# Adjacency masks as signs in 8-bit floats on ScalarE, degree sums on GpSimd, the scale's bound from row sums of |x|, and x in five chunks

**Profile.** How to read it: one execution, slowest core, us unless ns; L and a number is a source line. 1 busy time by engine, 2 the same in 40 slices (tenths; PEclk the granted TensorE clock), 3 DMA queues, 4 the chain that set the end, 5 groups by cost and what they waited for, 6 DMA issues and landing times.

```text
span 289.1 us, 3957 instructions
## 1 busy us (share of the span) xinstructions
PE 262.5 (91%) x1236; PEld 135.5 (47%) x1236; DVE 230.2 (80%) x298; ACT 56.8 (20%) x103; POOL 33.9 (12%) x34
## 2 busy tenths in 40 slices
PE   6499999999999999999999999999999999999100
PEld 6388886444444444444444444444444444444000
DVE  1558999999999877777677777777776789999884
ACT  2123396001010000000011000000000200164662
POOL 0000000003113110111332221111112100010000
PEclk9899999999999999999999999999999999999855
DMA  6999995999999999999999999999999940024455
GB/s 179 322 345 350 343 321 120 225 270 309 313 322 324 319 323 321 326 321 322 320 322 321 316 319 316 318 319 317 316 316 318 319 125 0 1 73 109 108 146 145
DMA packets 21802, 76.03 MB, mean 263 GB/s; under 512 B 2848, under 2 KB 3360, under 8 KB 21792
## 3 DMA queue, kind: packets, MB, share of 16 engines
q1 hardware_dynamic: 11728, 40.05, 46.4%
q10 hardware_dynamic: 10064, 35.85, 40.5%
HBM read 71.70 MB, written 4.19 MB: 262 GB/s over the span
## 4 chain that ended last, share of the span: by engine, by line
PE 66%; DVE 14%; DMA 11%; issue 5%; ACTq 1%; DVEq 1%; ACT 0%
PE agg L543 55%; PE h_ps L509 9%; DMA adj_f<-in_adj_dram 8%; DMA x_sb<-in_x_dram 4%; PE xT_ps L498 2%; DVE g_sb L415 2%; DVE stats L403 2%; DVE mask L288 2%; DVE deg L390 2%; DVE parts L331 1%; DVE mv L407 1%; DVE maskT L296 1%; DVE g_sb L427 1%; DVE newton L442 1%; DVE rstd L445 1%
## 5 line engine op out<-in xcount | busy, mean ns | idle before, releaser
L543 PE MATMUL agg<-parts,maskT 128*128 128x512 f16 x1024 | 221.4, 379 | 0.2 <-DVE maskT L296 0.2
L543 PEld LDWEIGHTS agg<-parts,maskT 128*128 128x128 fp8e5 x1024 | 100.1, 98 | 121.2 <-DVE maskT L296 0.7
L288 DVE TENSOR_SCALAR mask<-adj_f 128x4096 uint8<-128x4096 f32 x32 | 76.7, 2397 | 34.4 <-DMA adj_f<-in_adj_dram 34.4
L187 POOL TENSOR_TENSOR g_sb<-hilo 128x256 f32 x28 | 33.2, 1184 | 223.3 <-ACT hilo L228 147.6
L296 DVE STREAM_TRANSPOSE maskT<-mask 128x1024 uint32<-128x1024 uint32 x32 | 39.9, 1245 | 3.0
L307 DVE TENSOR_TENSOR deg_acc<-deg_acc,maskT 128x2048 uint16<-128x2048 uint16 x32 | 39.8, 1245 | 1.1
L228 ACT COPY hilo<-agg 128x512 f32<-128x512 f32 x24 | 14.0, 584 | 133.9 <-PE agg L543 124.2
L509 PE MATMUL h_ps<-maskT 128*128 128x256 f32 x128 | 31.2, 389 | 0.3 <-ACT maskT L209 0.3
L509 PEld LDWEIGHTS h_ps<-maskT 128*128 128x128 f32 x128 | 24.0, 197 | 3.3 <-DMA maskT<-in_L_gnn_b_dram 0.5
L234 ACT ACTIVATE g_sb<-g_sb,shift,rstd 128x256 f32<-128x256 f32 x31 | 16.0, 588 | 4.8 <-DVE shift L453 4.8
L318 DVE TENSOR_TENSOR g_sb<-h_ps,maskT 128x512 f32<-128x512 f32 x16 | 11.0, 685 | 4.6 <-PE h_ps L509 4.5
(11 more groups left out here) (40 smaller groups left out, 31.8 us busy)
## 6 DMA issues: line engine op xcount, KB each, us to landing
adj_f<-in_adj_dram SPq DMA_DIRECT2D x64, 512.0 KB, 19.8
adj_f<-in_adj_dram ACTq DMA_DIRECT2D x64, 512.0 KB, 18.6
out_dram<-g_sb SPq DMA_DIRECT2D x28, 128.0 KB, 2.0
x_sb<-in_x_dram SPq DMA_DIRECT2D x2, 512.0 KB, 12.2
x_sb<-in_x_dram ACTq DMA_DIRECT2D x2, 512.0 KB, 11.6
x_sb<-in_x_dram ACTq DMA_DIRECT2D x2, 384.0 KB, 8.9
x_sb<-in_x_dram SPq DMA_DIRECT2D x2, 384.0 KB, 8.9
out_dram<-g_sb SPq DMA_DIRECT2D x4, 96.0 KB, 1.9
```

What stands on the lines that cost most here:

```text
L187: nc.gpsimd.tensor_tensor(g_sb[:, bass.ds(2 * i + j, 1), :], hilo[:, j:j + 1, 0:F], hilo[:, j:j + 1, F:2 * F], ALU.add).then_inc(g_ready, 1)
L288: nc.vector.tensor_scalar(mask8[:], adj_f[:, r % STAGE], 0.0, float(MARK), ALU.not_equal, ALU.mult).then_inc(mask_made, 1)
L543: last = nc.tensor.matmul(agg[:, r % BANKS, :], words[:, k % WORD::WORD], parts[:, k, :], start=(k == 0), stop=(k == T - 1))
```

**Old kernel.**

| what | value |
|---|---|
| median of three runs | 295.3 us |
| profiled execution: span | 289.1 us |
| PE busy | 262.5 us (91%) |
| DVE busy | 230.2 us (80%) |
| ACT busy | 56.8 us (20%) |
| POOL busy | 33.9 us (12%) |
| read from HBM, written | 71.70 MB, 4.19 MB |
| mean DMA rate over the span | 263 GB/s |

**Computes.**

```python
A = (adj != 0).astype(float32)
hidden = x @ W + b
deg = sum(A, axis=0)
out = layernorm(x + A @ hidden / deg[:, None])   # over the last axis, eps 1e-5
```

**Modification.**

- A slab's mask is made by ScalarE as Sign of the fp32 entries, written as an 8-bit float, and VectorE keeps one bit of each byte with a bitwise AND on 32-bit words. The first three slabs are still made by VectorE alone, among the pairs 8, 11 and 14. The byte mask has two buffers in place of one.
- The degree sums move to GpSimd, as 32-bit integer adds of 1024 words a slab. The result copy hilo has one buffer in place of two.
- The scale's bound is taken from sums of |x|, with Abs and an accumulated output on ScalarE, in place of the largest |x| on VectorE; the factor F falls away. The scale is made at pair 6 in place of 8, and the splits start at pair 7 in place of 9.
- x comes in chunks of 1, 1, 2, 2 and 2 groups (a group is four row tiles) in place of 1, 3 and 4. Both halves of the load of slab t + 4 go out once the mask of slab t is made; on ScalarE that is after the sign of slab t, which stands behind the copy of result t - 8.

```diff
-X_CHUNKS = (1, 3, 4)
-TURN, SPREAD, SPLIT = 7, 8, 9
-MASK_AT, TURN_AT = 7, 8
-LOAD_AT = (1, 3, 5, 7)
+X_CHUNKS = (1, 1, 2, 2, 2)
+TURN, SPREAD, SPLIT = 5, 6, 7
+SUM_AT = (0, 0, 1, 2, 3, 3, 4, 4)
+LOAD_AT = (0, 1, 2, 3)
+MASK_AT = {8: 0, 11: 1, 14: 2}
+BY_VECTOR = len(MASK_AT)
...
     for u in range(SPLIT, PAIRS):
+        if u in MASK_AT:
+            if k <= u - 1:
+                split_after[u].append(k)
+                k += 1
+            continue
         while k <= u - 1 and len(split_after[u]) < 2:
...
+        def wait_stage(queue, t):
+            if t < BY_VECTOR:
+                queue.wait_ge(mask_made, t + 1)
+            else:
+                queue.wait_ge(mask_signed, t + 1 - BY_VECTOR)
...
+            for t in range(STAGE, T):
+                wait_stage(sp, t - STAGE)
+                load_adj(sp, t // WORD, t % WORD, (0, 1))
...
+            def count_edges(t, r):
+                pool.wait_ge(maskT_ready, t + 1)
+                nc.gpsimd.tensor_tensor(deg_acc[:], deg_acc[:], maskT[:, r], ALU.add).then_inc(deg_added, 1)
...
+            def add_halves(t):
+                pool.wait_ge(agg_copied, t + 1)
...
+            with pool.Fori(0, T // RING - 1) as i:
+                for r in range(RING):
+                    add_halves(RING * i + r)
+                    pool.wait_ge(deg_added, RING * i + (r + RING))
+                    count_edges(RING * i + (r + RING), r)
...
+            def sum_x(m):
+                act.wait_ge(x_landed[x_chunk_of(m)], 16 * QUADS)
+                if m > 0:
+                    act.wait_ge(x_summed, m)
+                nc.scalar.activation(x_abs.rearrange("p (t f) -> p t f", t=WORD), x_sb[:, WORD * m:WORD * (m + 1), :],
+                                     ACT.Abs, accum_out=x_sum[:, m:m + 1]).then_inc(x_summed, 1)
...
+            def sign_slab(t):
+                if t >= BY_VECTOR:
+                    act.wait_ge(adj_landed[t % STAGE], 16 * QUADS * (t // STAGE + 1))
+                    act.wait_ge(maskT_ready, t - 1)
+                    nc.scalar.activation(mask8[:, t % 2].bitcast(F8), adj_f[:, t % STAGE], ACT.Sign,
+                                         saturate=False).then_inc(mask_signed, 1)
+                if t + STAGE < T:
+                    wait_stage(act, t)
+                    load_adj(act, (t + STAGE) // WORD, (t + STAGE) % WORD, (2, 3))
...
+            for t in range(RING):
+                sign_slab(t)
+            for t in range(RING, T):
+                copy_aggregate(t - RING)
+                sign_slab(t)
...
+            def mask_bytes(t):
+                if t < BY_VECTOR:
...
+                    nc.vector.tensor_scalar(mask8[:, t % 2], adj_f[:, t % STAGE], 0.0, float(MARK), ALU.not_equal,
+                                            ALU.mult).then_inc(mask_made, 1)
+                else:
+                    words = mask8[:, t % 2].bitcast(U32)
+                    dve.wait_ge(mask_signed, t + 1 - BY_VECTOR)
+                    nc.vector.tensor_scalar(words, words, MARK * 0x01010101, None,
+                                            ALU.bitwise_and).then_inc(mask_made, 1)
...
-            def count_edges(t, r, first):
...
-                nc.vector.tensor_tensor(deg_acc[:].bitcast(U16), deg_acc[:].bitcast(U16),
-                                        maskT[:, r].bitcast(U16), ALU.add).then_inc(deg_added, 1)
...
-            def max_x(m):
...
-                    nc.vector.scalar_tensor_tensor(out=unscale, in0=lead, scalar=float(F), in1=b_max, op0=ALU.mult,
+                    nc.vector.scalar_tensor_tensor(out=unscale, in0=lead, scalar=1.0, in1=b_max, op0=ALU.mult,
```

More of the change, by code:

```diff
@@ L27 @@
 BANKS = 4
-X_CHUNKS = (1, 3, 4)
-TURN, SPREAD, SPLIT = 7, 8, 9
-MASK_AT, TURN_AT = 7, 8
-LOAD_AT = (1, 3, 5, 7)
+X_CHUNKS = (1, 1, 2, 2, 2)
[4 more added lines that the diff above has]
+BY_VECTOR = len(MASK_AT)
+COPY_AT = (1, 3)
 EPS = 1e-5
@@ L83, in build @@
         adj_f = sb("adj_f", [P, STAGE, QUADS, QC], F32)
-        mask8 = sb("mask8", [P, QUADS, QC], U8)
+        mask8 = sb("mask8", [P, 2, QUADS, QC], U8)
         maskT = sb("maskT", [P, RING, GROUPS, P], U32)
-        hilo = sb("hilo", [P, 2, 2 * F], F32)
+        hilo = sb("hilo", [P, 2 * F], F32)
         deg_acc = sb("deg_acc", [P, GROUPS, P], U32)
@@ L96, in build @@
         inv_deg = sb("inv_deg", [P, T], F32)
-        x_max = sb("x_max", [P, GROUPS], F32)
+        x_sum = sb("x_sum", [P, GROUPS], F32)
         col = sb("col", [P, 12], F32)
@@ L105, in build @@
         xT_sb = early[:, 1024:2048].rearrange("p (k j n) -> p k j n", k=2, j=2 * KC)
+        x_abs = parts[:, T - 2:T].rearrange("p t f -> p (t f)")
         part_max, all_max, both_max = col[:, 0:2], col[:, 2:4], col[:, 4:6]
@@ L116, in build @@
         xT_ready, xT_copied = sem("xT_ready"), sem("xT_copied")
-        h_ready, h_biased, x_maxed = sem("h_ready"), sem("h_biased"), sem("x_maxed")
+        h_ready, h_biased, x_summed = sem("h_ready"), sem("h_biased"), sem("x_summed")
         max_step, max_turned, max_spread = sem("max_step"), sem("max_turned"), sem("max_spread")
@@ L120, in build @@
         hi_ready, lo_ready = sem("hi_ready"), sem("lo_ready")
-        mask_made, maskT_ready, deg_added = sem("mask_made"), sem("maskT_ready"), sem("deg_added")
+        mask_signed, mask_made = sem("mask_signed"), sem("mask_made")
+        maskT_ready, deg_added = sem("maskT_ready"), sem("deg_added")
         agg_full, agg_copied, g_ready = sem("agg_full"), sem("agg_copied"), sem("g_ready")
-        deg_step = sem("deg_step")
+        deg_step, deg_zero = sem("deg_step"), sem("deg_zero")
         hi_added = sem("hi_added")
@@ L182, in _ @@
                                     pattern=[[-1, P]], channel_multiplier=1).then_inc(ident_ready, 1)
[L184 to L188, removed]
+            nc.gpsimd.memset(deg_acc[:], 0).then_inc(deg_zero, 1)
+            pool.wait_ge(deg_zero, 1)
+            def count_edges(t, r):
+                pool.wait_ge(maskT_ready, t + 1)
+                nc.gpsimd.tensor_tensor(deg_acc[:], deg_acc[:], maskT[:, r], ALU.add).then_inc(deg_added, 1)
+            halves = hilo[:].rearrange("p (k f) -> p k f", k=2)
+            def add_halves(t):
+                pool.wait_ge(agg_copied, t + 1)
+                nc.gpsimd.tensor_tensor(g_sb[:, bass.ds(t, 1), :], halves[:, 0:1, :], halves[:, 1:2, :],
+                                        ALU.add).then_inc(g_ready, 1)
+            count_edges(0, 0)
+            for t in range(1, RING):
+                pool.wait_ge(deg_added, t)
+                count_edges(t, t)
+            with pool.Fori(0, T // RING - 1) as i:
[3 more added lines that the diff above has]
+                    count_edges(RING * i + (r + RING), r)
+            for t in range(T - RING, T - WORD):
+                add_halves(t)
         @block.scalar
@@ L193, in _ @@
             act.dma_start(b_sb, b.rearrange("(a f) -> a f", a=1).broadcast_to([P, F])).then_inc(w_landed, 16)
-            load_x(act, 1, (2, 3))
+            for c in range(1, len(X_CHUNKS)):
+                load_x(act, c, (2, 3))
             act.wait_ge(zeros_ready, 1)
             nc.scalar.copy(warm, eps)
+            def sum_x(m):
[4 more added lines that the diff above has]
+                                     ACT.Abs, accum_out=x_sum[:, m:m + 1]).then_inc(x_summed, 1)
             def split_hi(u):
@@ L209, in _, with copy_aggregate @@
                 nc.scalar.copy(xT_sb[:, u % 2], xT_ps[:, u % 2]).then_inc(xT_copied, 1)
-                if u + 2 < len(X_CHUNKS):
-                    load_x(act, u + 2, (2, 3))
                 if u in LOAD_AT:
                     load_adj(act, 0, LOAD_AT.index(u), (2, 3))
-                if u == SPLIT + 1:
+                for m in range(GROUPS):
+                    if SUM_AT[m] == u:
+                        sum_x(m)
+                if u == SPLIT:
                     act.wait_ge(scale_ready, 1)
-                for k in split_after[max(u - 1, 0)]:
+                for k in split_after[u]:
                     split_hi(k)
-            for k in split_after[PAIRS - 1] + split_after[PAIRS]:
+            for k in split_after[PAIRS]:
                 split_hi(k)
[L220 to L224, removed]
+            def sign_slab(t):
[7 more added lines that the diff above has]
+                    load_adj(act, (t + STAGE) // WORD, (t + STAGE) % WORD, (2, 3))
+            def copy_aggregate(t):
                 act.wait_ge(agg_full, t + 1)
-                act.wait_ge(g_ready, t - 1)
-                nc.scalar.copy(hilo[:, k % 2], agg[:, k]).then_inc(agg_copied, 1)
+                if t >= 1:
+                    act.wait_ge(g_ready, t)
+                nc.scalar.copy(hilo[:], agg[:, t % BANKS]).then_inc(agg_copied, 1)
             def normalise(m):
@@ L242, in root @@
                                      bias=eps).then_inc(std_ready, 1)
[L244 to L255, removed]
+            for t in range(RING):
[3 more added lines that the diff above has]
+                sign_slab(t)
```

(45 more changed lines are left out.)

**After the run.** The kernel now needs 9.0% more time.

The changed kernel takes 315.84 us, the median of four runs (310.41 to 321.57), beside 290.96 us for the kernel before (286.45 to 296.1): slower by some 25 us. Executions of either kernel fall into faster and slower ones, and the ratio compares the faster alone (310.41 and 314.07 us against 286.45 and 286.61): 1.090, 95% interval 1.075 to 1.105.

A forecast was written before the change was run, and what follows sets the result against it. The last adj slab's landing was taken to bound the kernel: 6 to 7 us off, about 3 back, 1 to 2 off for buffers drained sooner, making 5 us; predicted 289.5 us, from 281 to 297.

The forecast's parts named there:

- That the last adj landing sets the end: Chain of waits: the last adj transfer, then mask, transpose and count, leads to the degree sum at 241.55 us.
- That mask and count work taken off VectorE is worth nothing in the stream: Between 70 and 230 us, with DMA engines full: 76.7 us of masks and the counts gain nothing by themselves.
- this stall: Between 42 and 55 us only 163 GB/s flow, staging buffers being full: 6.4 us lost, 5 to 7 to win.
- That the stream keeps its 319 GB/s: Adj loads between 70 and 230 us: DMA engines full at 319 GB/s, the rate used to size the stall.
- One more mask before the splits end uses that up, so TensorE's second slab starts near 54.55 us: Front: smaller x chunks start pairs 3 to 4 us sooner; one more mask uses that up, leaving TensorE as before.
- The price behind the last landing: After the last adj slab: slower sign and GpSimd count give back 3 us, the AND 0.5 to 1.
- The strongest way to the other side: GpSimd's adds outrun a slab's 6.5 us or hold VectorE's splits; count lags. Slower by over 2%: chance 0.14.
- the forecast's 303 us: Kernel time, about 303 us, if GpSimd's adds outrun a slab or hold VectorE's splits and the count lags.

**Why the prediction was wrong.**

The changed kernel was forecast at 289.5 us, 5.8 us under the 295.3 us of the kernel before, and measured 315.84 us beside 290.96 us for the kernel before, 9% slower. The main cause is that ScalarE's halves of three slabs were asked for late and behind SyncE's: with that alone put right the kernel took 291.7 us. The steps in turn:

- **That the last adj landing sets the end: right.** The degree sum waits for it, and the end stands 47 us behind the degree sum before and after the change, whatever else moved. Before, the degree sum started at 241.55 us; in the changed kernel it started at 272.81 us in the first profile and at 260.68 and 267.57 us in two more.
- **That mask and count work taken off VectorE is worth nothing in the stream: right.** With all masks put back on VectorE and nothing else the kernel took 311.48 us, and with the counts put back 311.33 us, beside 309.42 us for the changed kernel in the same group.
- **"With three masks made among the pairs, SyncE's halves of slabs 4 to 6 can start during the product with W, and this stall mostly goes": the step that failed.** It took 5 to 7 us off the last landing for this, on one half of each slab, and left out the other. ScalarE's halves stand behind all its splits in program order: before the change they went out at 48.4, 53.2 and 59.2 us, the second and third together with SyncE's; after it all three went out from 59.9 us on, SyncE's at 37.3, 47.7 and 58.0 us. The bytes that SyncE fetched alone were of no use until ScalarE's had come. The stall moved and did not go: 213 GB/s in place of 163 between 42 and 55 us, but 48 in place of 242 between 55 and 60 us, and by 70 us 1.9 MB less had been moved than before, some 6 us lost in place of 5 to 7 won.
- **The main cause of the slower time is this late and lopsided issue.** With nothing changed but ScalarE's loads for slabs 4, 5 and 6 issued among the pairs, the kernel took 291.7 us beside 292.54 us for the kernel before and 309.42 us for the changed kernel. In the first profile the degree sum came 31.3 us late: some 6 us are the bytes missing at 70 us, 3.4 us the longer chain behind the last landing, and the rest, near 22 us, a slower stream; in the quickest profile (260.68 us) that rest is some 10 us. So the late issue costs in two ways. First, half-slabs that travel alone travel slowly: 212 to 221 GB/s between 60 and 70 us with the DMA engines counted busy, against 296 GB/s in the kernel before. Second, the stream behind is slower, as the next point says.
- **That the stream keeps its 319 GB/s, which the sum took for granted: wrong.** It stays slower once it has begun lopsided: between 70 and 230 us it ran at 285, 304 and 292 GB/s in the changed kernel's three profiles and at 296 and 306 in the two variants that kept the late issue (counts or masks back on VectorE), but at 316, 319 and 329 in the three that asked for both halves together (ScalarE's issue moved forward, the same with the counts on VectorE, and SyncE's held back), and at 319 in the kernel before. The five lopsided ones average 297 GB/s; over 160 us, that in place of 319 is 11 us. The one that held SyncE back until ScalarE was ready moved nothing for 15 us and still took no longer than the changed kernel: 301.88 us, and 303.05 us is the changed kernel's fastest run. The rate goes with the way the stream begins in all nine of these profiles; why it does not recover by itself is not shown, for both queues have about half of the DMA engines' time each there.
- **"One more mask before the splits end uses that up, so TensorE's second slab starts near 54.55 us": mis-sized.** VectorE's last split ended at 51.0 us before and at 63.7 us after, and TensorE can start its second slab only behind it. Two more masks with their transposes, and not one, stand among the pairs, 3.5 us each; and the 16 splits took 5.4 us more, 1079 ns in the mean in place of 743, because GpSimd's count runs beside them. With only the counts put back on VectorE the splits took 743 ns again and ended at 58.4 us. What was to pay for it did not come: the 3 to 4 us by which pairs were to start sooner were at most 1.8 us in three profiles (the matmuls of pair 2 at 15.8, 15.3 and 16.4 us for 17.1), and from pair 7 on the pairs ran later than before. This lateness is what makes ScalarE late, but it cost little by itself: with ScalarE's loads issued among the pairs the splits ended later still, at 65.0 us, and the time was that of the kernel before. The Trainium skill, SBUF — State Buffer, section "Who interferes with whom", says that a VectorE instruction with two SBUF inputs contends with a GpSimd instruction that reads SBUF, whichever came first holding the other up; the trace agrees: two splits that began 0.35 us behind a count of 2.36 us took 3.23 us, and two without a count 1.40 us.
- **The price behind the last landing: right.** 2.4 us a mask became 3.62 us for the sign and 0.7 for the AND, and the count 2.35 us in place of 1.25; from the start of the last slab's mask to the degree sum it is 8.3 us against 4.9. The parts of the forecast make 3.5 to 4 us, its sum said about 3, and 3.4 were measured.
- **The strongest way to the other side named GpSimd's adds.** They did hold the splits, but the count never lagged, which the forecast's 303 us rested on: the adds took 2.35 and 0.73 us a slab, and GpSimd waited for the transposes. Even the 4.7 and 1.2 us that it named make 5.9 us, less than the 6.5 us of a slab.

What is left open, beside the slower stream: with ScalarE's loads issued among the pairs the change is worth between a few us less and a few us more than nothing (medians 291.7 against 292.54 us, fastest 288.61 against 282.21; with the counts on VectorE too 289.65 against 293.57, fastest 285.0 against 286.99); the spread of the runs does not allow more.

**What to carry to other kernels.**

A buffer filled by two queues is as early as the later of them: when one queue gets work sooner, look where the other's issue stands in its engine's program, and move both or neither. A load that stands behind compute in an engine's order inherits every delay of that compute. And a half that is fetched alone is not only useless until its partner comes; if it fills one half of the partitions, it was fetched here at two thirds of the rate, 212 GB/s for 319.

**What the runs showed of the hardware.**

- Transfers into partitions 64 to 127 alone, from one queue, moved 212 GB/s while the DMA engines counted as busy; two queues with equal shares that, by their order of issue, wrote the same side of the partitions at a time moved 218 GB/s, and two queues on different sides 327 GB/s in the same stretch of the changed kernel. "Busy" of the DMA engines (share 1.02 to 1.03) is the same in all three and says nothing about the rate. SyncE's queue, alone and with partitions 0 to 63 alone, moved 209 GB/s from 45 to 50 us with the masks on VectorE, but 225 to 252 GB/s over the 2 us from 60 to 62 us in four profiles, which no run explains. The Trainium skill, SBUF — State Buffer, section "Door 1: The DMA port swizzle", gives 196 GB/s measured and 218 as the limit for partitions 0 to 63, half of the 16 ports; the 209, 212 and 218 GB/s agree, the short stretches lie above. The Trainium skill, SBUF — State Buffer, section "Can I just issue two DMAs to hit both halves?", says that two transfers to the two halves gain only 6% over one; here, with several loads outstanding in each queue, the measurement decides otherwise: 327 against 212 GB/s for one queue on one side, half as much again.
- GpSimd's 32-bit add of 1024 words a partition took 2.35 us, and VectorE's 16 two-input splits, with three such adds among them, 1079 ns in the mean for 743.
- ScalarE's Sign of 4096 elements with 8-bit output took 3.62 us, 0.88 ns an element.
